# The output projection of the linear branch in fp16 halves, with a matmul of 256 columns for the high half

**Profile.** How to read it: one execution, slowest core, us unless ns; L and a number is a source line. 1 busy time by engine, 2 the same in 40 slices (tenths; PEclk the granted TensorE clock), 3 DMA queues, 4 the chain that set the end, 5 groups by cost and what they waited for, 6 DMA issues and landing times.

```text
span 947.5 us, 36866 instructions
## 1 busy us (share of the span) xinstructions
PE 851.2 (90%) x16904; PEld 655.9 (69%) x16904; DVE 565.9 (60%) x981; ACT 430.7 (45%) x969; POOL 378.3 (40%) x465
## 2 busy tenths in 40 slices
PE   2487889999689999887889999999999999999977
PEld 1244555555355555553687999989999898998967
DVE  7868768888558888754538164472634627256280
ACT  1268658787478788864133314143140422404100
POOL 6566646666266666420005125070340704306000
PEclk9789979999889999999899999999999999999997
DMA  7003200000000000000620000000000000000000
GB/s 227 1 2 147 122 1 2 2 1 2 1 1 2 1 2 1 2 2 0 142 54 4 3 15 3 4 16 3 15 4 4 15 3 15 3 8 11 3 9 7
DMA packets 12522, 20.38 MB, mean 22 GB/s; under 512 B 3236, under 2 KB 11216, under 8 KB 11728
## 3 DMA queue, kind: packets, MB, share of 16 engines
q1 hardware_dynamic: 12368, 18.03, 6.5%
HBM read 16.98 MB, written 1.05 MB: 19 GB/s over the span
## 4 chain that ended last, share of the span: by engine, by line
PE 48%; DVE 2%; issue 0%; POOL 0%; POOLq 0%; ACT 0%; DVEq 0%
PE psum L1380 19%; PE psum L1432 13%; PE psum L1389 9%; PE psum L1418 7%; DVE o_s L1334 1%; PE psum L1404 1%; DVE k_acc L1299 1%; DVE recip L1326 0%; DVE denom L1323 0%; DVE v_s L1315 0%; POOLq L1147 0%; POOL y_sb L1243 0%; POOL y_sb L1241 0%; ACT y_sb L1277 0%; DVEq L1298 0%
## 5 line engine op out<-in xcount | busy, mean ns | idle before, releaser
L1380 PE MATMUL psum<-xn_t,lin_w 128*64 128x128 f16 x6144 | 179.6, 220 | 2.8 <-issue 2.6
L1380 PEld LDWEIGHTS psum<-xn_t,lin_w 128*64 128x64 f16 x6144 | 174.2, 111 | 7.7 <-issue 4.6
L1315 DVE TENSOR_TENSOR v_s<-psum,k_sum 128x1024 f32<-128x1024 f32 x64 | 78.4, 1225 | 137.8 <-PE psum L1380 132.9
L1234 POOL TENSOR_TENSOR k_acc<-k_acc,v_s 128x1024 f32<-128x1024 f32 x49 | 115.9, 2365 | 94.4 <-ACT v_s L1264 89.5
L1432 PE MATMUL psum<-wo_sb,o_s 64*128 64x128 f32 x2048 | 125.1, 279 | 2.6 <-DVE o_s L1334 2.6
L1432 PEld LDWEIGHTS psum<-wo_sb,o_s 64*128 64x128 f32 x2048 | 119.5, 192 | 5.8 <-DVE o_s L1334 2.7
L1241 POOL TENSOR_TENSOR y_sb<-y_sb,bo_sb 128x256 f32<-128x256 f32 x8 | 5.8, 730 | 278.2 <-ACT y_sb L1277 278.2
L529 ACT ACTIVATE prob<-psum,negmax,rn 128x128 f32<-128x128 f32 x256 | 113.1, 465 | 3.9 <-POOL negmax L410 2.7
L1270 ACT ACTIVATE q_s<-psum 128x1024 f32<-128x1024 f32 x64 | 65.5, 1023 | 75.6 <-PE psum L1380 75.6
L1389 PE MATMUL psum<-xn_t,lin_w 128*128 128x256 f16 x768 | 96.6, 279 | 1.1 <-PEq L174 1.1
L1334 DVE TENSOR_TENSOR o_s<-psum,recip 128x512 f32<-128x512 f32 x128 | 88.5, 691 | 4.4
(11 more groups left out here) (148 smaller groups left out, 1273.1 us busy)
## 6 DMA issues: line engine op xcount, KB each, us to landing
wo_sb<-in_L_attn_Wo SPq DMA_DIRECT2D x2, 2048.0 KB, 17.6
lin_w<-in_L_attn_Wq SPq DMA_DIRECT2D x1, 2048.0 KB, 7.9
lin_w<-in_L_attn_Wk SPq DMA_DIRECT2D x1, 2048.0 KB, 13.0
lin_w<-in_L_attn_Wv SPq DMA_DIRECT2D x1, 2048.0 KB, 17.4
wqkv_sb<-in_L_ffn_wqkv SPq DMA_DIRECT2D x2, 768.0 KB, 5.2
lin_w<-in_L_attn_x SPq DMA_DIRECT2D x2, 512.0 KB, 6.2
lin_w<-rotary SPq DMA_DIRECT2D x1, 1024.0 KB, 7.3
x_back<-in_L_attn_x SPq DMA_DIRECT2D x8, 128.0 KB, 2.3
```

Source lines behind the costliest of these rows:

```text
L1234: nc.gpsimd.tensor_tensor(k_acc[:, :, :], k_acc[:, :, :], k_parts[n], ALU.add).then_inc(k_added, 1)
L1315: nc.vector.tensor_tensor(v_s[:, :, g * GH:(g + 1) * GH], by_head("v", g).rearrange("p n s -> p s n"), k_sum[:, :].unsqueeze(2).broadcast_ ...
L1380: last = nc.tensor.matmul(by_head(kind, g)[h * HALF:(h + 1) * HALF, n, :], weight(WEIGHT[kind], i, a), xn_t[:, b, t, h, :], start=(k == 0) ...
```

**Old kernel.**

| what | us |
|---|---|
| three timed runs | 947.72, 950.05, 952.42 (median 950.05) |
| the profiled execution: its time, its span | 949.35, 947.5 |
| PE, DVE, ACT, POOL busy | 851.2, 565.9, 430.7, 378.3 |
| line 1432 (output projection), PE busy | 125.1 |
| line 1380 (q and v projections), PE busy | 179.6 |
| line 1277 (ScalarE takes the projected output), idle before it, waiting for PE | 184.2 |

**Task.**

```python
q = relu((x @ Wq).reshape(b, s, 64, 64)) * SCALE
k = relu((x @ Wk).reshape(b, s, 64, 64))
v = (x @ Wv).reshape(b, s, 64, 64)
kv = einsum('bsid,bsjd->bsdj', k, v)
out = einsum('bsid,bsdj->bsij', q, kv)
out = out / (einsum('bsid,bsd->bsi', q, k.sum(axis=2))[..., None] + EPS)
return out.reshape(b, s, 4096) @ Wo + bo      # Wo: 4096 x 128, 2048 tokens in all
```

**Patch.** The weights Wo are scaled by a power of two and split into an fp16 high and an fp16 low half. This is done in the kernel, in eight chunks of 1,024 columns: VectorE finds the peak, ScalarE writes the high half and the scaled original, and GpSimd subtracts to get the low half, each chunk behind the one before. Three chunks are asked for at the end of turn 0 and five in turn 1, in ScalarE's and GpSimd's order between the evictions and additions of k and q.

The outputs `o_s` are split likewise, piece by piece: a piece is now two rows j (256 columns), so there are 32 in a turn. ScalarE copies a piece to fp16 (`high_o`), VectorE subtracts to get the low half (`low_o`), and PE waits for that. For each row and each half of the partitions there are now two fp16 matmuls: the high half of the outputs by both halves of Wo (256 columns), and the low half of the outputs by the high half of Wo (128 columns). Two pieces lie behind each of the last four units of q, three behind each unit of v. There are two buffers of halves in the first turn, four in the others, and 32 for the last turn's outputs. ScalarE takes two sums of 128 columns where it took one, and GpSimd adds them first. `x_back` has one buffer in place of two, and `fold` lies in `ident`.

```diff
@@ -1119,11 +1119,15 @@
 
     xn_t, gate, ident, psum = (keep[n] for n in ("xn_t", "gate", "ident", "psum"))
     lin_parts = keep["lin_w"][:, :].bitcast(FP16)
+    lin_spare = lin_parts[:, 2 * 3 * LIN:2 * (3 * LIN + SPLIT)]
     PASSES = [(HIGH, HIGH), (HIGH, LOW), (LOW, HIGH)]
     NG = 8
     GH = LH // NG
-    Y_PIECES = 4
-    Y_PIECE = LD // Y_PIECES
+    Y_PIECE = 2
+    Y_PIECES = LD // Y_PIECE
+    WO_CHUNK = 8
+    WO_CHUNKS = LD // WO_CHUNK
+    PEAKS = 4
     Y_BANK = 6
 
     UNITS_OF_TURN = []
@@ -1136,6 +1140,14 @@
     SLOT_OF = {unit: place % 4 if place < PRODUCT_PHASE else (place - PRODUCT_PHASE) % 3
                for place, unit in enumerate(UNITS_OF_TURN)}
     Y_SLOT = 3
+
+    Y_AFTER = {}
+    piece = 0
+    for unit in [("q", g) for g in range(KSUM_AFTER, NG)] + [("v", g) for g in range(NG)]:
+        count = 2 if unit[0] == "q" else 3
+        Y_AFTER[unit] = range(piece, piece + count)
+        piece += count
+    assert piece == Y_PIECES
     PER = {"k": NG, "ksum": 1, "q": NG, "v": NG, "out": NO}
     WEIGHT = {"q": 0, "k": 1, "v": 2}
 
@@ -1152,17 +1164,21 @@
             return ctx.enter_context(nc.semaphore(name))
 
         wo_sb = sb("wo_sb", [P, LD, DIM])
+        wo_scale = sb("wo_scale", [P, 8])
+        wo_peak = sb("wo_peak", [P, PEAKS])
+        first_halves = sb("first_halves", [P, 2, 2, Y_PIECE * WT], FP16)
+        y_low = first_halves[:, 0, :, :].rearrange("p a n -> p (a n)").bitcast(FP32).rearrange("p (a n) -> p a n", n=DIM)
         bo_sb = sb("bo_sb", [P, DIM])
 
         q_s = sb("q_s", [P, WT, LH])
         v_s = sb("v_s", [P, WT, LD + 2])
         o_s = sb("o_s", [P, LD, WT])
         k_acc = sb("k_acc", [P, GH // 2, 2 * WT])
-        fold = sb("fold", [P, HALF])
+        fold = ident[:, 0:HALF]
         k_sum = sb("k_sum", [P, WT])
         denom = sb("denom", [P, 2, 2, GT])
         recip = sb("recip", [P, 2, 2, GT])
-        x_back = sb("x_back", [P, 2, 2, DIM])
+        x_back = sb("x_back", [P, 2, DIM])
         y_sb = sb("y_sb", [P, 2, DIM])
 
         spent = [(CT * (n % 2) + WT // 8 * (n // 2), WT // 8) for n in range(NG - 1)]
@@ -1172,14 +1188,50 @@
             k_parts.append(part.rearrange("p (n s) -> p n s", s=2 * WT))
 
         wo_in = sem("lin_wo_in")
...
+        peak_ready, top_ready, all_top_ready, wo_step = sem("wo_peak_ready"), sem("wo_top_ready"), sem("wo_all_top"), sem("wo_step")
+        wo_high, wo_low = sem("wo_high"), sem("wo_low")
+        o_high, o_low, y_step = sem("o_high"), sem("o_low"), sem("y_step")
...
-        y_filled, y_taken, y_chain = sem("y_filled"), sem("y_taken"), sem("y_chain")
+        y_taken, y_chain = sem("y_taken"), sem("y_chain")
         o_ready, stored = sem("o_ready"), sem("stored")
...
+
+        def wo_raw(c):
+
+            return wo_sb[:, c * WO_CHUNK:(c + 1) * WO_CHUNK, :].rearrange("p j n -> p (j n)")
+
+        def wo_chunk(c, part):
+
+            if c == 0:
+                return lin_spare[:, part * SPLIT:(part + 1) * SPLIT]
+            return wo_raw(c - 1).bitcast(FP16)[:, part * SPLIT:(part + 1) * SPLIT]
+
+        def wo_halves(j):
+            c, row = divmod(j, WO_CHUNK)
+            both = lin_spare if c == 0 else wo_raw(c - 1).bitcast(FP16)
+            return both.rearrange("p (a n) -> p a n", a=2)[:, :, row * DIM:(row + 1) * DIM]
+
+        def o_buffers(c):
+
+            return {0: 2, TURNS - 1: Y_PIECES}.get(c, 4)
+
+        def o_half(c, piece, part):
+
+            size = Y_PIECE * WT
+            n = piece % o_buffers(c)
+            if c == 0:
+                return first_halves[:, n, part, :]
+            at = (2 * n + part) * size
+            if c == TURNS - 1:
+                return lin_parts[:, at:at + size]
+            return wo_raw(WO_CHUNKS - 1).bitcast(FP16)[:, at:at + size]
+
+        def o_piece(piece):
+            return o_s[:, piece * Y_PIECE:(piece + 1) * Y_PIECE, :].rearrange("p j s -> p (j s)")
 
         def runs_in(kind, t):
 
@@ -1236,21 +1287,36 @@
...
+                nc.gpsimd.tensor_tensor(y_sb[:, :, :], y_sb[:, :, :], y_low[:, :, :], ALU.add).then_inc(y_chain, 1)
...
+            def low_wo(c):
+                pool.wait_ge(wo_high, nth(c, 2, 1))
+                nc.gpsimd.tensor_tensor(wo_chunk(c, LOW), wo_raw(c), wo_chunk(c, HIGH), ALU.subtract).then_inc(wo_low, 1)
+
+            pool.wait_ge(top_ready, 1)
+            nc.gpsimd.partition_all_reduce(wo_scale[:, 1:2], wo_scale[:, 0:1], P, REDUCE_MAX).then_inc(all_top_ready, 1)
+            for c in range(3):
+                low_wo(c)
+            for t in range(1, TURNS):
+                if t == 1:
+                    low_wo(3)
+                    low_wo(4)
+                for n in range(1, NG):
+                    add_k(t, n)
+                if t == 1:
+                    for c in range(5, WO_CHUNKS):
+                        low_wo(c)
+                finish(t - 1)
             finish(TURNS - 1)
 
         @block.scalar
@@ -1271,21 +1337,59 @@
                                      ACT.Relu).then_inc(taken["q"], 1)
 
             def take_y(c):
-                act.wait_ge(y_filled, c + 1)
+                act.wait_ge(y_step, nth(c, Y_PIECES, Y_PIECES - 1))
                 if c:
                     act.wait_ge(o_ready, c)
-                nc.scalar.activation(y_sb[:, :, :], psum[:, Y_BANK:Y_BANK + 2, 0:DIM], ACT.Identity,
-                                     scale=keep["w_scale"][:, 2, 3:4]).then_inc(y_taken, 1)
+                for n, to in enumerate((y_sb, y_low)):
+                    last = nc.scalar.activation(to[:, :, :], psum[:, Y_BANK:Y_BANK + 2, n * DIM:(n + 1) * DIM], ACT.Identity,
+                                                scale=wo_scale[:, 5:6])
+                last.then_inc(y_taken, 1)
+
+            def high_wo(c):
+                if c == 0:
+                    act.wait_ge(wo_step, 5)
+                else:
+                    act.wait_ge(wo_low, c)
+                for to in (wo_chunk(c, HIGH), wo_raw(c)):
+                    nc.scalar.activation(to, wo_raw(c), ACT.Identity, scale=wo_scale[:, 4:5]).then_inc(wo_high, 1)
+
+            def high_o(c, piece):
+
+                if piece == 0:
+                    act.wait_ge(taken["out"], done("out", c + 1, NO - 1))
+                    if c == 1:
+                        act.wait_ge(wo_low, WO_CHUNKS)
+                    if c == TURNS - 1:
+                        act.wait_ge(filled["v"], done("v", TURNS - 1, NG - 1))
+                spent = nth(c, Y_PIECES, piece) - o_buffers(c)
+                if c < TURNS - 1 and spent > 0:
+                    act.wait_ge(y_step, spent)
+                nc.scalar.activation(o_half(c, piece, HIGH), o_piece(piece), ACT.Copy).then_inc(o_high, 1)
 
             for t in range(TURNS + 1):
                 if 0 < t < TURNS:
                     for n in range(NG):
+                        if t == 1 and n < 2:
+                            high_wo(3 + n)
                         take_k(t, n)
-                if t < TURNS:
+                    if t == 1:
+                        high_wo(5)
+                for kind in ("q", "v") if t < TURNS else ():
                     for g in range(NG):
-                        take_q(t, g)
+                        if t == 1 and (kind, g) in (("q", 3), ("q", 5)):
+                            high_wo(6 + (g - 3) // 2)
+                        for piece in Y_AFTER.get((kind, g), ()) if t else ():
+                            high_o(t - 1, piece)
+                        if kind == "q":
+                            take_q(t, g)
+                if t == TURNS:
+                    for piece in range(Y_PIECES):
+                        high_o(t - 1, piece)
                 if t:
                     take_y(t - 1)
+                else:
+                    for c in range(3):
+                        high_wo(c)
 
         @block.vector
         def _(dve):
@@ -1328,16 +1432,41 @@
 
             def take_out(t, g):
                 if t > 1 and g == 0:
-                    dve.wait_ge(y_filled, t - 1)
+                    dve.wait_ge(o_low, nth(t - 2, Y_PIECES, Y_PIECES - 1))
                 by = recip[:, g % 2].unsqueeze(1).broadcast_to([P, LD, 2, GT])
                 to = o_s[:, :, g * 2 * GT:(g + 1) * 2 * GT].rearrange("p j (h s) -> p j h s", h=2)
                 nc.vector.tensor_tensor(to, by_token(g)[:, :, :, 0:LD].rearrange("p h s j -> p j h s"), by,
                                         ALU.mult).then_inc(taken["out"], 1)
 
-            for part in range(2):
-                rows = slice(part * HALF, (part + 1) * HALF)
-                last = nc.vector.tensor_copy(fold[rows, :], ident[rows, rows])
-            last.then_inc(fold_ready, 1)
+            def find_wo_peak(n):
+                rows = LD // PEAKS
+                dve.wait_ge(wo_in, 3 * 16)
+                nc.vector.tensor_reduce(wo_peak[:, n:n + 1], wo_sb[:, n * rows:(n + 1) * rows, :].rearrange("p j n -> p (j n)"),
```

(103 more changed lines are left out.)

**Outcome.** Change in run time: +0.76%.

The changed kernel takes 956.48 us (median; 954.63 to 958.23) against 950.08 us before: a ratio of 1.0076, with a 95% interval from 1.0048 to 1.0104. It is 6.4 us slower. The profiled execution has a span of 955.0 us against 947.5 us. PE is busy for less time (837.6 us, it was 851.2), so work did leave PE, and more idle time was added than work was taken away.

The account below looks back on a forecast made before the run. PE sets the time in the linear branch, then VectorE and the hand-over become the limit. Six turns give 20 us, turn 1 loses 14 less 4, the tail gives 1: about 11, cut to 8, so 942 us, range 929 to 957.

Parts of the forecast that it names:

- A row of the projection: Output projection: an fp16 row j takes about 173 ns if the two partition halves run side by side, against 240 ns before.
- The case named for the slower side: Output projection: partition halves' weight loads don't overlap, row over 200 ns, gain below 2 us a turn, 956 us; slower: 0.26.
- The sum: Whole kernel: six turns give 20 us, turn 1 loses 14 less 4, the tail gives 1; about 11, cut to 8.
- the old 240 ns a row: Output projection before the change: 64 rows in four stretches of 3.84 us on PE, 240 ns a row.
- the sum had 3.3: Six turns: each 3.3 us shorter, from 4.3 us saved on rows less 1.0 us taken off; 20 us together.
- 4 us of gain: Turn 1: its own gain from the cheaper projection, set against 14 us of losses there.
- The engine named as the new limit: Unit of v with three pieces: VectorE, with the hand-over from ScalarE to VectorE to PE; 2.49 us against PE's 2.43.
- 1.0 us a turn: Each turn: deduction from the 4.3 us row gain for VectorE and the hand-over from ScalarE to VectorE to PE.
- 10 us of stalls in turn 1: Turn 1: chunks of the Wo split stand ahead of evictions and additions of k and q, about 10 us lost.
- 4 us for them: Turn 1: having only two buffers of halves slows its pieces by some 4 us more.
- ScalarE pace the last projection: The end: 32 x 0.47 = 15 us against 17.48, extra copy and addition about 1.2 us; gain 1 us.
- allowance of 3 us: Whole kernel: a few us off the gain for a row slower than 173 ns, taking about 11 us to 8.

**Why the prediction was wrong.**

The prediction was 942 us, and the kernel took 956.48 us, 6.4 us more than the 950.08 before. The main cause is turn 1, which grew from 58.6 to 77.9 us. The weights Wo are split there by a chain of ScalarE and GpSimd that keeps ScalarE from evicting k, which cost 14.3 us of that turn, and the first turn has only two buffers of output halves, which cost 7.1. With the split taken off VectorE and ScalarE (GpSimd only rounds Wo to fp16, so the output is not the reference's) and with four buffers in turn 1, the same matmuls took 934.10 us, less than the kernel before by 1.6%.

- **A row of the projection was judged right.** The prediction gave an fp16 row 173 ns, by the columns that it streams. It takes 0.16 us: a block of four rows takes 0.77 us and one of six 1.09. The case named for the slower side had the weight loads of the two partition halves not overlap and a row take over 200 ns; that did not happen. It ended at 956 us, which is what the kernel took, and at a gain under 2 us a turn, which came too, but by luck: the blocks, and not the rows, took the gain.
- **The blocks were left out.** The sum took the old 240 ns a row as the matmuls' own time, and did not ask what more blocks cost. The change cuts the projection of a turn into twelve blocks between the units of q and v, where it had four. The kernel before with its fp32 projection in twelve blocks took 968.51 us in place of 950, and 0.32 us for each further block in a turn, without any wait of PE. In the changed kernel a block has 0.13 us beside its rows, and a unit of q or v that stands alone takes 1.46 us and not 1.35, so a block costs 0.24 us; this is read from its lines, and no run changed the number of blocks there. The rows save 3.8 us in a turn (64 times 0.06: 0.22 for an fp32 row by the run with twelve blocks, 0.16 for an fp16 one). Twelve blocks at 0.24 in place of four at 0.32 take back about 1.6, and the wait at the end of the turn 0.3. A turn became 1.9 us shorter, 57.96 to 56.07, where the sum had 3.3: some eight of the missing microseconds over six turns. In turn 1 the sum had 4 us of gain; without the split and with four buffers that turn took 56.7 us, 1.9 less than in the kernel before.
- **The engine named as the new limit was not one.** The sum took off 1.0 us a turn because VectorE has 2.49 us of work for a unit of v with three pieces, against 2.43 on PE. PE needs 2.56 us for it, 1.46 and 1.09, and VectorE 2.32, since three pieces in a row take it 1.09 and not 1.27; it waits 0.33 us for PE in most such units, and PE waits for it only 0.32 us, at the end of the turn. The 1.0 us stands where the blocks and that wait took back about 1.9, and its reason is not what the trace shows.
- **The split of Wo was seen and undersized.** The sum had 10 us of stalls in turn 1 and none in turn 0. With the split taken off VectorE and ScalarE alone the kernel took 941.22 us, 15.3 less; turn 1 was shorter by 14.3 and turn 0 by 3.4, and the untouched part ahead was longer by 1.7. The chain itself was sized well: 4.42 us a chunk, 2.19 of ScalarE and 2.13 of GpSimd with the hand-overs. So were PE's waits behind it in turn 1: 4.46 us for ScalarE, then 4.37 and 0.25 for the first halves, 9.1 in all. What the sum lacked are two things. In turn 0 PE waits 2.17 us for a copy of VectorE that stands behind the search for the peak of Wo; two kernels with the split took 45.7 and 44.1 us for that turn and four without it 42.1 to 43.8, so some 2 us go to it. And after each of PE's long waits the granted clock is 0.50, the lower level, over the next 5 us or so: a product, a k unit, a piece and a q unit take 2.01, 2.74, 1.47 and 2.77 us in place of 1.16, 1.49, 0.83 and 1.53. These four groups add 4 us to the waits, and with the groups next to them it is some 5, the rest of the 14.3. The Trainium skill, TensorE: Matmul & The Clock Gate, the section "What's actually happening", has a half-rate state that the clock falls to when PE is not busy; the trace agrees, with 0.50 after both waits and 1.00 in turns 2 to 7, where no wait is over 0.32 us.
- **The two buffers were seen and undersized.** The sum had 4 us for them. Four buffers alone took the kernel from 956.48 to 949.96 us, and the eight units of v in turn 1, with their pieces, from 28.0 to 20.9. The third piece behind each unit of v had to wait for a buffer that the first one frees, then for ScalarE and VectorE in a row: 0.64 us, and a unit with its pieces took 3.37 us and not 2.56.
- **The end went better than forecast.** The sum had ScalarE pace the last projection at 0.47 us a piece, 15 us. ScalarE needs 9.9 us for all 32, 0.31 each, since one starts before the other has ended; the 0.47 was the time of a single eviction out of PSUM, and a single one of these copies takes 0.40. PE was the last, with 12.8 us against 17.48. A longer wait ahead of it (3.50 us, it was 2.59) and the extra copy and addition took back 2 of these 4.7 us.

By stages the sum was off by +9 us in turn 1, +9 in the six turns behind it, +3 in turn 0, -2 at the end and -1 in the untouched part ahead. The allowance of 3 us that it made for a slower row covered a part of it.

**What to carry to other kernels.**

Count the preparation of a cheaper operand where it lies: work that is done once still costs its whole chain if it stands in the queue of the engine that frees the buffers of the one that is the limit. A wait of the limiting engine can also cost more than its length: here 9.1 us of waits came with some 5 us of matmuls at the lower clock. Price a row of matmuls and a block of them apart, by two blocks of different size; when pieces are made smaller to suit a buffer, the number of blocks is what changes. And a buffer count that holds for all turns but the first needs its own sum for the first, with the hand-overs written down in a row.

**What the runs showed of the hardware that was not expected.**

A block of matmuls with 64 rows and 128 columns of weights between units with 128 rows and 64 columns costs PE time that no wait explains. The kernel before, with its projection cut into twelve blocks in place of four, lost 0.32 us for each further block, which is two changes from one kind of matmul to the other, with no idle time in the trace. In the changed kernel, with fp16 in the blocks, it is 0.24 us by the lines of one turn. Four units of q in a row, with a wait and a signal of their own each, took 5.39 us there, 1.35 each, and 1.46 when a block lies on either side, so it is not the waits and signals of a unit. The Trainium skill, TensorEngine Tiling (Array Packing), the section "Key Properties", says that a change of tiling mode drains TensorE; the trace is in keeping with that, and if that is the cause, one change costs about 0.16 us here, an estimate by half of 0.32. No run here tells the change of tiling from other differences between the two kinds of matmul, so the cause stays open.
